# A GpSimd wait for landed rows at every odd quad of a gather loop

### Which function is being tuned?

```python
edge_index = jnp.stack([src, dst])
x = _layernorm(x + _L0_gnn_ref(x, edge_weight, src, dst))            # segment_sum(w * x[src], dst)
x = _layernorm(x + _L1_gnn_ref(x, edge_index, ...))                  # attention over 8 heads on xl[src], xr[dst]
x = _layernorm(x + _L2_gnn_ref(x, edge_index, edge_attr_64, ...))    # relu(relu([x[src], x[dst], rel] @ W1 + b1) @ W2 + b2), summed
x = _layernorm(x + _L3_gnn_ref(x, src, dst, ...))                    # mean of x[src], gates
```

### Which lines change?

At quads 1, 3, 5, ... of a turn GpSimd now waits, before it starts the quad's four gathers, until all four gathers of the quad in front have landed. That is 7 waits in a turn, 98 in a layer and 392 in the kernel. The gathers, their order, the ring and the other engines' programs stay as they are.

```diff
                     for q in range(QB):
                         s = q % RING
                         pool.wait_ge(src_idx_ready, NQ * l + n * QB + q + 1)
+                        if q % 2 == 1:
+                            pool.wait_ge(gathered[(q - 1) % RING], 16 * TQ * ((NQ // RING) * l + uses(n, q - 1, RING) + 1))
                         pool.sem_inc(pool_step, 1)
                         for t in range(TQ):
                             pool.indirect_dma_start(
                                 g[:, s * TQ + t, :], None, table,
                                 bass.IndirectOffsetOnAxis(srcq[:, s * TQ + t:s * TQ + t + 1].bitcast(U32), 0),
                             ).then_inc(gathered[s], 16)
```

### What does the profiler show before the change?

One profiled execution on the slowest core, in us unless ns is written; L12 is line 12 of the kernel. 1 busy time (PEld: TensorE's weight loads), 2 busy tenths in 40 slices (PEclk: granted clock), 3 DMA queues, 4 the chain that ended last, 5 costly groups with the idle time before them and its releaser, 6 DMA issues.

```text
span 4796.6 us, 76059 instructions
## 1 busy us (share of the span) xinstructions
PE 3023.5 (63%) x18493; PEld 2653.3 (55%) x18493; DVE 2247.8 (47%) x6640; ACT 1117.3 (23%) x3073; POOL 3420.3 (71%) x3514
## 2 busy tenths in 40 slices
PE   4555555533888888886368888888734544445543
PEld 3444444422777777786258888888633433334433
DVE  7444444445677777776534444444361112111127
ACT  1111111101333333332122222222241111212114
POOL 7777777756777777775677777777737777777761
PEclk7555555556788888887579999999955555555566
DMA  6473333322677777764267777777513333333321
GB/s 151 120 213 104 105 105 105 105 52 83 185 185 190 186 189 183 191 179 123 59 166 208 205 207 205 207 207 207 143 48 100 104 102 104 104 103 104 105 57 39
DMA packets 899701, 663.99 MB, mean 138 GB/s; under 512 B 109871, under 2 KB 829405, under 8 KB 899566
## 3 DMA queue, kind: packets, MB, share of 16 engines
q10 hardware_dynamic: 495632, 295.95, 21.7%
q0 software_dynamic: 113792, 229.18, 19.2%
q1 hardware_dynamic: 290142, 137.51, 10.2%
HBM read 414.27 MB, written 247.94 MB: 138 GB/s over the span
## 4 chain that ended last, share of the span: by engine, by line
POOL 54%; issue 24%; PE 8%; DVE 6%; DMA 4%; ACT 1%; DVEq 1%; POOLq 1%; ACTq 0%; SPq 0%
POOL g L442 49%; PE bank L523 7%; DMA g<-xl,srcq 2%; POOL agg L484 2%; PE bank L528 1%; POOL b_by_rank L493 1%; POOL xr_by_rank L493 1%; POOL partial L473 1%; DVE bst L1157 1%; DVE quads L1121 1%; DMA agg<-partial,nidx 0%; POOLq L439 0%; ACT part_s L780 0%; DMA g<-a_src,srcq 0%; DMA partial<-part_s 0%
## 5 line engine op out<-in xcount | busy, mean ns | idle before, releaser
L523 PE MATMUL bank<-g,quads 128*128 128x128 f32 x3136 | 790.3, 433 | 986.5 <-DMA g<-x,srcq 414.6
L523 PEld LDWEIGHTS bank<-g,quads 128*128 128x128 f32 x3136 | 682.9, 321 | 1089.8 <-issue 1040.9
L442 POOL DMA_INDIRECT g<-xl,srcq x784 | 793.2, 1012 | 239.1 <-issue 227.8
L442 POOL DMA_INDIRECT g<-x,srcq x784 | 751.8, 959 | 280.0 <-issue 237.5
L442 POOL DMA_INDIRECT g<-a_src,srcq x784 | 757.7, 966 | 239.2 <-issue 238.3
L442 POOL DMA_INDIRECT g<-in_x,srcq x784 | 744.6, 950 | 244.6 <-issue 237.8
L528 PE MATMUL bank<-ident,g 128*128 128x128 f32 x1568 | 474.0, 302 | 324.5 <-DMA g<-xl,srcq 152.2
L523 PE MATMUL bank<-quads,work 128*128 128x128 f32 x3136 | 641.3, 297 | 0.0
L796 ACT COPY srcq<-srct 128x4 int32 (+1 forms) x784 | 149.7, 191 | 1751.5 <-PE bank L523 1595.5
L523 PEld LDWEIGHTS bank<-quads,work 128*128 128x128 f32 x3136 | 538.3, 215 | 0.0
L523 PE MATMUL bank<-msg,quads 128*128 128x144 f32 (+1 forms) x3136 | 485.4, 301 | 2.5 <-issue 1.3
(11 more groups left out here) (302 smaller groups left out, 4340.9 us busy)
## 6 DMA issues: line engine op xcount, KB each, us to landing
partial<-part_s ACTq DMA_DIRECT2D x588, 256.0 KB
partial<-part_s ACTq DMA_DIRECT2D x196, 288.0 KB
work<-local_rank ACTq DMA_DIRECT2D x392, 128.0 KB
work<-xr_by_rank SPq DMA_DIRECT2D x784, 64.0 KB
work<-b_by_rank SPq DMA_DIRECT2D x784, 64.0 KB
work<-in_rel_t ACTq DMA_DIRECT2D x196, 128.0 KB
g<-in_x,srcq POOLq DMA_INDIRECT x784
g<-xl,srcq POOLq DMA_INDIRECT x784
```

The costliest lines, as they stand in the source:

```text
L442: pool.indirect_dma_start(g[:, s * TQ + t, :], None, table, bass.IndirectOffsetOnAxis(srcq[:, s * TQ + t:s * TQ + t + 1].bitcast(U32), 0), ...
L523: return nc.tensor.matmul(to, lhsT, rhs, start=start, stop=stop, skip_group_check=True)
```

### What were the times without the change?

| | us |
|---|---|
| median of 3 runs | 4794.48 (4788.83 to 4794.98) |
| the profiled execution | 4798.39, span 4796.6 |
| GpSimd busy | 3420.3 (71%) |
| TensorE busy | 3023.5 (63%) |
| VectorE busy | 2247.8 (47%) |
| ScalarE busy | 1117.3 (23%) |
| chain that ended last | GpSimd 54%, of it the gathers of line 442 49%; issue 24%; TensorE 8%; DMA 4% |

### Faster or slower?

The kernel now needs 19.9% more time.

| | before | after |
|---|---|---|
| median, us | 4791.71 (4782.71 to 4795.59, 8 runs) | 5743.6 (5738.68 to 5749.39, 8 runs) |
| span of the profiled execution, us | 4796.6 | 5751.5 |

The ratio is 1.199, with a 95% interval of 1.198 to 1.201: 952 us more. (The medians of the runs side by side stand here; the three runs ahead of the prediction gave 4794.48 us.)

A forecast was written before the change was run, and what follows sets the result against it. The prediction took GpSimd's chain of gathers to bound the kernel; 382 us for layers 0 and 3 plus 519 us for layers 1 and 2 gave 901 us on 4794 us, stated as 5690 us, between 5480 and 5860 us.

The forecast's parts named there:

- GpSimd bounds the kernel and its ring never holds it back: Whole kernel: 3,136 gathers follow one another at 1.25 us each; the ring of seven quads never delays GpSimd.
- A quiet transfer lands 2.5 us after its start: DMA landing in light traffic: 2.5 us from the start of its instruction, used for layers 0 and 3.
- GpSimd wakes 0.7 us later: At each new wait: GpSimd's next gather starts 0.7 us after landing, taken down from 0.9 us read in the profile.
- Layers 0 and 3 cost 1.95 us a wait, 382 us: Layers 0 and 3, 196 waits: 2.5 us landing plus 0.7 us waking less 1.25 us, together 382 us.
- Layers 1 and 2 cost 2.65 us a wait, 519 us: Layers 1 and 2, 196 waits: estimated 3.2 us landing plus 0.7 us waking less 1.25 us, together 519 us.
- the reason for going below 3.79 us: Layers 1 and 2: a pausing GpSimd leaves less in the queue, so landing was estimated at 3.2 us.
- The other reason, fuller queues because of the windows: Layers that also load windows: the queue is fuller, so a transfer lands after 3.79 us instead of 2.5 us.
- The upper case, 5880 us: Whole kernel: with 0.9 us waking and 3.79 us landing throughout, the time would be 5880 us.
- An end that is not slower: Whole kernel: shorter queues let rows land inside the existing gap, about 4790 us; chances 0.01 faster, 0.01 the same.

### Why was the prediction right?

The main cause of the 952 us: GpSimd was the bound of all four sweeps, and each of 392 waits put on its chain the landing of the newest gather and GpSimd's waking behind it, less the 1.25 us that pass between two gathers anyway: 952 / 392 = 2.43 us each. The forecast was 5690 us, between 5480 and 5860 us; measured were 5743.6 us. One wait, taken apart in layer 3 in a kernel that has it one gather later: the rows land 2.53 us after their gather starts, GpSimd's next gather starts 0.79 us after that, and 1.25 us of the 3.3 us would have passed anyway, which leaves 2.07 us. ("Waking" is the time from the landing to the start of GpSimd's next gather.) That the landing and waking are what costs, not the wait instruction, is shown by three runs. With 336 waits of the same kind for the quad two back, whose rows had nearly all landed, the kernel took 4810.2 us, against 4793.8 us without any. With the 392 waits one gather later it took 5333.8 us, and two gathers later 4966.4 us, against 5743.6 us.

- *GpSimd bounds the kernel and its ring never holds it back* (the gathers follow at 1.25 us, and refills cost no more than the usual 0.3 us gap). Right. After the change as well it waits for a refill of the indices 33 times, and never over 0.3 us. So TensorE, at a granted clock of 0.67 over the span instead of 0.71 and busy for 3229 us instead of 3023.5 us, lengthened nothing through the ring: it kept up with a slower stream.
- *A quiet transfer lands 2.5 us after its start.* Right: 2.53 us in the wait above, and 2.54 us as the median of the waited-for gathers in layers 0 and 3, by the semaphore counts in the trace. The Trainium skill, "DMA: Bandwidth & Descriptors", section "Anatomy of one DMA — SWDGE (gpsimd) path", gives about 2.0 us of fixed cost and lays most of it on the confirmation of the last write. In this trace the whole is 2.53 us, half a microsecond longer, and 1.59 us of it pass after the end of GpSimd's 0.94 us instruction; how much of that is confirmation no run here shows.
- *GpSimd wakes 0.7 us later* (0.9 us in one row, cut by guess for other code that stood there). 0.79 us, so the term was 0.09 us short per wait, 35 us in all.
- *Layers 0 and 3 cost 1.95 us a wait, 382 us.* This term was too small: they grew by 239 + 205 = 444 us. Besides the waking, layer 0 isn't quiet throughout. While the large fills and stores of SyncE's queue ran (283 to 345 us; the DMA engines' share was about 1.0, 290 GB/s) gaps of 4.4 to 6.2 us stood ahead of five waiting gathers, and three of 5.3 to 6.5 us stood at the start (22 to 53 us), under that queue's first loads and stores. Layer 3's median gap was 2.38 us, that is 2.08 us over the 0.30 us of before.
- *Layers 1 and 2 cost 2.65 us a wait, 519 us,* from a guess of 3.2 us for the landing, between the quiet 2.5 us and 3.79 us read from a single transfer. The size was right, 244 + 264 = 508 us. By the semaphore counts in the traces these gathers landed 3.7 and 4.0 us after their start on average before the change; after it the waited-for ones landed after 3.2 and 3.1 us, those of the other quads, which have gathers close behind them, after 4.5 and 4.4 us. So the reason for going below 3.79 us, that a pausing GpSimd leaves less in the queue, agrees with the traces; that the guess came so close is luck. The other reason, fuller queues because of the windows, held only in part. With the windows cut to an eighth, the kernel took 5729.2 us, 14 us less; with ScalarE's column loads cut too, 5655.8 us, 88 us less, and the gaps were nearly as short as in layer 3. The Trainium skill, on the same page under "Queues, rings and completion order", has each DMA engine take the queues in turns, packet by packet. By that rule a gather's last rows wait behind other queues' packets, and the runs with fewer of them agree in sign; they don't tell this from other contention.
- *Not in the forecast's sum:* the gathers themselves got shorter (GpSimd's busy time in the four sweeps fell from 3047 to 3006 us, 41 us), and 16 gaps of 1.6 to 1.8 us appeared elsewhere, 24 us.
- *The upper case, 5880 us:* 0.9 us of waking, and 3.79 us of landing in layers 1 and 2, add up to 4794 + 421 + 674 = 5889 us, and with 3.79 us in all four layers to 6142 us.
- *An end that is not slower, if landing took under half of what the rows show:* with 0.7 us of waking it would have had to take under 0.55 us, less than a quarter of 2.5 us.

The sum, each term by the gaps: 392 x 2.08 = 815 us for a quiet landing with waking; 98 x (0.63 + 0.55) = 116 us for the longer landings in layers 1 and 2; 34 + 7 us for those of layers 0 and 3; 24 us for the 16 gaps; less 41 us for the shorter gathers. That makes 955 us, against 952 measured. The forecast of 901 us came 51 us short: 62 us too few for the two layers taken as quiet, 11 us too many for the others.

Open: with the wait one gather later the mean landing of the waited-for rows grew by 0.9 us in layer 1, while layers 0 and 3 kept theirs and layer 2's got 0.2 us shorter. With the wait two gathers later it grew by 0.9 us in layer 1 and by 0.5 us in layer 2. No run separates the cause.

### What carries over to other kernels?

In this kernel a wait on the newest transfer of the queue cost landing plus waking less what passes anyway, and the same kind of wait on a transfer issued longer ago cost almost nothing. Landing plus waking were 3.3 us in a quiet layer; where the next gather was due 3.75 us after the one waited for, the wait was free. Before you put such a wait on the engine that bounds the kernel, read from the trace how long the newest landing takes while the other queues are at work, not only in a quiet stretch. And look at the longest gap in the profile's "issue" line as well as at its DMA lines: here that line rose from 0.3 to 6.2 us and held 283 of the 392 new waits.

### What did the runs show of the hardware that was not expected?

- The same landing released TensorE after 0.22 us and GpSimd after 0.79 us, in a wait of layer 3.
- Four times in each layer of the changed kernel the gather behind a waiting one starts 1.6 to 1.8 us late instead of 0.30 us, always 184 gathers apart (numbers 205, 389, 573 and 757 of the layer, counted from 0). In the kernel before there are no such gaps. With the wait for the quad two back there are five of 0.6 to 1.8 us at some of the same places; with the wait two gathers later there are two of 0.6 to 1.4 us in each of layers 1 and 2, at other places, and none in the other layers. What GpSimd does then was not tried.
- How long a landing took under load did not follow the bytes alone: 224 KB less a quad on SyncE's queue took 0.17 and 0.11 us off the mean gap of layers 1 and 2, and the cut on ScalarE's queue on top of it, 112 KB less in layer 1 and 208 KB less in layer 2, took off another 0.30 and 0.42 us. The two cuts were not tried in the other order.
